# Linear-attention scan: Gram entries taken from the projection stage, 8-token blocks solved with prepared 4x4 inverses, state updates added by VectorE

## The diff under test

In the projection stage TensorE now multiplies each head's keys with themselves (and, for the last 256 tokens, with the queries) in chunks of 128 tokens, one head behind the projections. VectorE cuts the 8x8 diagonal blocks out with a mask, sums them into place, and the Gram entries are stored to DRAM, the key ones scaled by minus beta over 128. In the scan they are loaded with a broadcast over the partitions, 4 transfers of 7 x 128 values a partition for the keys of a super, and one of 4 x 8 x 128 for the queries. The products, the matmuls with ones and ScalarE's copies of the Gram entries are gone. GpSimd multiplies the decays in and inverts the two unit triangular 4x4 blocks of every 8x8 block; with them VectorE solves a block in three products of 128 x 128, three sums over the innermost 4, and one add of 128 x 32. The state updates leave TensorE without the identity products; VectorE adds them from PSUM to the decayed state, in four sums of 128 x 512 a super. The decay table is kept once and not twice, values are loaded into the tile of the right-hand sides, and the filler counts of the query supers are raised. Cut to its core:

```diff
+            def gram(h):
+                pe.wait_ge(kc_done, h + 1)
+                pe.wait_ge(silu_done, conv_no(M * h + MATS.index("q")) + 1)
+                after(pe, gram_cut, 2 * h)
+                kqh = kq[h // HC % 2][:, :, h % HC, :]
+                for f in range(FT):
+                    own = kc[h % 2][:, f * P:(f + 1) * P]
+                    if f < FT - QT:
+                        last = pe.matmul(tp[0][:, f * P:(f + 1) * P], own, own, start=True, stop=True)
+                    else:
+                        both = kqh.rearrange("p (i c) t -> p i c t", c=QSUP)[:, 1:3, 4 * (f - QT):4 * (f - QT) + 4, :]
+                        bank = tp[0][:, QT * P:] if f == FT - QT else tp[1][:, 0:QT * P]
+                        last = pe.matmul(bank, own, both, start=True, stop=True)
+                last.then_inc(gram_mm, 1)
...
+                if h and m == "v":
+                    gram(h - 1)
+            gram(H - 1)
...
+                if m == "a":
+                    act.wait_ge(silu_done, conv_no(M * h) + 1)
+                    after(act, gram_mm, h - 1)
+                    act.activation(kc[h % 2][:, :].rearrange("p (c t) -> p c t", t=SUP), res_of(h, "k"), ACT.Copy).then_inc(kc_done, 1)
...
+            def cut(h):
+                dve.wait_ge(gram_mm, h + 1)
+                if h == 0:
+                    dve.wait_ge(same_done, 3)
+                after(dve, gram_done, h)
+                own = same[:, :, :].rearrange("p b t -> p (b t)")
+                dve.tensor_tensor(gm[:, 0:FT, :], tp[0][:, :].rearrange("p (f t) -> p f t", t=P), mid(own, 1, FT), ALU.mult).then_inc(gram_cut, 1)
+                dve.tensor_tensor(gm[:, FT:, :], tp[1][:, 0:QT * P].rearrange("p (f t) -> p f t", t=P), mid(own, 1, QT), ALU.mult).then_inc(gram_cut, 1)
+            def blocks_of(h):
+                dve.wait_ge(gram_cut, 2 * h + 2)
+                for out, chunks in ((gk[:, 0:FT - QT + 1, h, :], gm[:, 0:FT - QT + 1, :]), (gk[:, FT - 1:, h, :], gm[:, FT:FT + 1, :]),
+                                    (gq[:, :, h, :], gm[:, FT - 1::QT, :])):
+                    ins = dve.tensor_reduce(out, chunks.rearrange("p f (b t) -> p f t b", t=BLK), mybir.AxisListType.X, ALU.add)
+                ins.then_inc(gram_done, 1)
...
-        Dp = two("Dp", [P, NB, N, BLK + 1, BLK + 1])
+        Dp = s_.sb("Dp", [P, NB, N, BLK, BLK + 1])
+        D0 = two("D0", [P, NB, N, BLK + 1])
+        DE = two("DE", [P, NB, N, BLK])
         suf = two("suf", [P, NB + 1, N])
-        KROW = [N * sum(BLK - 1 - i for i in range(s)) for s in range(BLK)]
-        QROW = [N * sum(BLK - i for i in range(s)) for s in range(BLK + 1)]
-        KP, QP = KROW[BLK - 1], QROW[BLK]
-        kk = s_.sb("kk", [P, NB, KP])
-        G = two("G", [P, NB, KP])
-        kq = s_.sb("kq", [P, NB, QP])
-        Gq = two("Gq", [P, NB, QP])
-        tmp = two("tmp", [P, HG, BLK])
+        HB = BLK // 2
+        Gr = s_.sb("Gr", [P, BLK - 1, NB, N, BLK])
+        KN = two("KN", [P, 2, NB, N, HB, HB])
+        KF = two("KF", [P, NB, N, HB, HB])
+        pq = s_.sb("pq", [P, 2 * NB * N, 3])
+        Gq = two("Gq", [P, NB, BLK, N, BLK])
+        tmp = two("tmp", [P, HG, HB, HB])
+        red = two("red", [P, HG, HB])
...
-        K_AT, Q_AT = {1: 0, 2: 1, 4: 2, 5: 3}, {0: 0, 1: 1, 2: 2, 3: 3, 4: 4}
-        def grams(c, p):
-            qs = [("q", c, Q_AT[p])] if p in Q_AT and is_q(c) else []
-            ks = [("k", c + 1, K_AT[p])] if p in K_AT and c < LAST else []
-            return qs + ks
...
-        FILLS, FILLQ = (4, 4, 4, 4, 4, 4, 2, 8), (2, 1, 0, 0, 0, 0, 2, 6)
-        UPDATES = {6: ((0, 0), (0, 1), (0, 2)), 7: ((0, 3), (1, 0)), 0: ((1, 1),), 1: ((1, 2),), 2: ((1, 3),)}
+        FILLS, FILLQ = (4, 4, 4, 4, 4, 4, 2, 8), (3, 3, 3, 3, 3, 3, 2, 6)
...
-            for s in range(BLK - 1):
-                m = BLK - 1 - s
-                ins = eng.tensor_tensor(kk[:, :, KROW[s]:KROW[s + 1]].rearrange("p j (n t) -> p j n t", n=N),
-                                         kbv[:, :, :, s + 1:], kv[:, :, :, s:s + 1].broadcast_to([P, NB, N, m]), ALU.mult)
-            ins.then_inc(kk_done, 1)
...
+            def load_grams(c):
+                after(sp, f_done, c)
+                after(sp, n_step, 12 * (c - 1) + 6)
+                for j in range(NB):
+                    src = gk_d[c:c + 1, j, 1:].rearrange("c t n s -> c t (n s)").broadcast_to([P, BLK - 1, N * BLK])
+                    sp.dma_start(Gr[:, :, j, :, :].rearrange("p t n s -> p t (n s)"), src).then_inc(g_in, 16)
+            def load_values(c):
+                u = c % 2
+                if c >= 2:
+                    for g in range(GR):
+                        sp.wait_ge(chain[g], CHAIN * (c - 1))
+                    after(sp, om_done, BLK * nq(c - 1))
+                sp.dma_start(r[u][:, :, :], v_d[:, c]).then_inc(v_in[u], 16)
+            def load_queries(c):
+                u = c % 2
+                after(sp, o_step, BLK * nq(c - 1))
+                sp.dma_start(Gq[u][:, :, :, :, :], gq_d[c - QSUP:c - QSUP + 1].broadcast_to([P, NB, BLK, N, BLK])).then_inc(gq_in[u], 16)
...
+                if c < LAST:
+                    load_grams(c + 1)
+                    load_values(c + 1)
+                    if is_q(c + 1):
+                        load_queries(c + 1)
...
+            def solve_rows(c):
                 u = c % 2
+                pool.wait_ge(g_in, 16 * NB * (c + 1))
+                pool.wait_ge(dp_step, DP * (c + 1))
+                if c >= 2:
+                    for g in range(GR):
+                        pool.wait_ge(chain[g], CHAIN * (c - 1))
+                n = 12 * c
+                dec = Dp[:, :, :, :, :].rearrange("p j n s t -> p (j n) s t")
+                gram = Gr[:, :, :, :, :].rearrange("p t j n s -> p t (j n) s")
+                for h in range(2):
+                    kn = KN[u][:, h, :, :, :, :].rearrange("p j n t s -> p (j n) t s")
+                    for t in range(1, HB):
+                        at = HB * h + t
+                        pool.tensor_tensor(kn[:, :, t, 0:t], gram[:, at - 1, :, HB * h:at], dec[:, :, HB * h:at, at], ALU.mult).then_inc(n_step, 1)
+                pool.tensor_tensor(KF[u][:, :, :, :, :].rearrange("p j n t s -> p (j n) t s"),
+                                   gram[:, HB - 1:, :, 0:HB].rearrange("p t n s -> p n t s"),
+                                   dec[:, :, 0:HB, HB:BLK].rearrange("p n s t -> p n t s"), ALU.mult).then_inc(f_done, 1)
+                f = KN[u][:, :, :, :, :, :].rearrange("p h j n t s -> p (h j n) (t s)")
+                pool.wait_ge(n_step, n + 6)
+                pool.tensor_tensor(pq[:, :, 0:2], f[:, :, 9:15:5], f[:, :, 4:10:5], ALU.mult).then_inc(n_step, 1)
+                pool.tensor_tensor(pq[:, :, 2:3], f[:, :, 14:15], f[:, :, 8:9], ALU.mult).then_inc(n_step, 1)
+                pool.wait_ge(n_step, n + 8)
+                pool.tensor_tensor(f[:, :, 8:14:5], f[:, :, 8:14:5], pq[:, :, 0:2], ALU.add).then_inc(n_step, 1)
+                pool.tensor_tensor(f[:, :, 12:13], f[:, :, 12:13], pq[:, :, 2:3], ALU.add).then_inc(n_step, 1)
+                pool.wait_ge(n_step, n + 10)
+                pool.tensor_tensor(pq[:, :, 2:3], f[:, :, 13:14], f[:, :, 4:5], ALU.mult).then_inc(n_step, 1)
+                pool.wait_ge(n_step, n + 11)
+                pool.tensor_tensor(f[:, :, 12:13], f[:, :, 12:13], pq[:, :, 2:3], ALU.add).then_inc(n_step, 1)
+            def q_pairs(c):
+                u = c % 2
+                pool.wait_ge(gq_in[u], 16 * (nq(c) // 2 + 1))
                 for s in range(BLK):
+                    f = Gq[u][:, :, s, :, s:]
+                    pool.tensor_tensor(f, f, Dp[:, :, :, s, s + 1:], ALU.mult).then_inc(dq_done, 1)
...
             decays(0)
-            pool.wait_ge(kk_done, 1)
+            solve_rows(0)
+            pool.wait_ge(kb_done, 1)
             keys(pool, 1)
             for c in range(NSUP):
                 if c and is_q(c - 1):
-                    q_pairs(c - 1)
                     o_mult(c - 1)
                 if c < LAST:
                     decays(c + 1)
+                    solve_rows(c + 1)
                 if c < LAST - 1:
                     state_decay(c, 0)
+                    state_decay(c, 1)
                 if c < LAST and is_q(c + 1):
-                    queries(c + 1)
-                if c < LAST - 1:
-                    state_decay(c, 1)
+                    q_pairs(c + 1)
                 if c + 2 < NSUP:
                     keys(pool, c + 2)
-            q_pairs(LAST)
             o_mult(LAST)
...
             def update(c, g, i):
-                if i == 0:
+                if i >= 2:
+                    pe.wait_ge(u_mm[g], ROWS * c + i - 1)
+                elif i:
                     pe.wait_ge(zf[g], NB * (c + 1))
-                elif g == 0 and i == 1:
-                    pe.wait_ge(x_out, x_no(c + 1, XS - 1) + 1)
-                elif i == 1:
-                    pe.wait_ge(s_sum[0], ROWS * c + 3)
+                elif g:
```

(132 more changed lines are left out.)

188 lines of the change are left out of this document (76 added, 112 removed).

## What the kernel has to compute

```python
x = x + 0.5 * ffn(layernorm(x))          # 16-level weights looked up by index, 512 -> 1376 -> 512
x = x + attn(layernorm(x))
x = x + 0.5 * ffn(layernorm(x))

# attn: 16 heads of 128; q, k, v = silu(causal conv of 4 taps(x @ W.T)); a, beta, g = sigmoid(...)
def step(S, inp):                        # for each head, S is 128 x 128
    q_t, k_t, v_t, a_t, b_t = inp
    err = S @ k_t - v_t
    S = S * a_t[:, None] - (b_t * err)[:, None] * k_t[None, :]
    return S, S @ q_t
# o = layernorm over the head's 128, times g, @ Wo.T
```

## The kernel as it stood

| what | value |
|---|---|
| time, median of 3 runs (lowest to highest) | 1362.38 us (1361.25 to 1370.83) |
| the profiled execution | 1353.81 us, span of its slowest core 1351.8 us |
| cores of that execution | 1333.8 to 1351.9 us, granted TensorE clock 0.863 to 0.884 |
| busy: TensorE, VectorE, ScalarE, GpSimd | 82%, 74%, 49%, 42% of the span |
| first and last add of the block solver | 498.3 us and 1209.8 us |

### Profiler output for the unedited kernel

The page is one execution under the profiler, slowest core; times in us unless marked ns, Lnnn a source line. Parts: engine busy times, 40 slices in busy tenths (PEclk is TensorE's granted clock), DMA queues, the critical chain, the costliest instruction groups (busy, mean ns, idle before and its releaser), DMA issues. The chain is left out here.

```text
span 1351.8 us, 17081 instructions; the slowest of 8 cores (1333.8 to 1351.9 us)
## 1 busy us (share of the span) xinstructions
PE 1105.0 (82%) x4491; PEld 673.5 (50%) x4491; DVE 999.6 (74%) x3220; ACT 667.9 (49%) x1730; POOL 574.1 (42%) x667
## 2 busy tenths in 40 slices
PE   1767766599999368999999998888889888657998
PEld 1323322278888325555555555545545545414575
DVE  5999989667777369888888878687986878873310
ACT  7999898356666244554444543453452444311110
POOL 0000000245555175335564455398597588833000
PEclk9777777699999778988889988797996899857999
DMA  3522211038668512211112211102102101007600
GB/s 85 164 71 81 89 63 39 29 106 228 196 200 209 162 41 71 71 71 40 63 40 71 79 68 43 48 32 79 47 32 79 47 33 47 1 1 244 211 0 16
DMA packets 57007, 111.46 MB, mean 82 GB/s; under 512 B 4576, under 2 KB 37696, under 8 KB 52560
## 3 DMA queue, kind: packets, MB, share of 16 engines
q1 hardware_dynamic: 54896, 92.02, 21.5%
q10 hardware_dynamic: 2016, 18.35, 4.1%
HBM read 83.83 MB, written 26.53 MB: 82 GB/s over the span
## 5 line engine op out<-in xcount | busy, mean ns | idle before, releaser
L1161 ACT ACTIVATE sc_X<-sc_pX,sc_mask 64x16 f32<-64x16 f32 (+4 forms) x768 | 138.7, 274 | 88.7 <-PE sc_pC L1042 85.9
L1270 DVE TENSOR_TENSOR sc_pC<-sc_tmp,sc_pC 128x56 f32<-128x56 f32 (+6 forms) x896 | 162.7, 193 | 13.4
L1263 DVE TENSOR_TENSOR sc_tmp<-sc_G,sc_pC 128x56 f32<-128x56 f32 (+6 forms) x896 | 157.3, 185 | 12.6
L933 POOL TENSOR_TENSOR sc_S<-sc_S,sc_Ab 128x1024 f32<-128x1024 f32 x28 | 65.7, 2348 | 194.7 <-issue 173.5
L306 ACT ACTIVATE f_lev<-f_m,f_half_of,f_less 128x1024 uint16<-128x1024 int32 (+2 forms) x102 | 137.3, 1455 | 13.5 <-PE f_po L266 6.9
L257 PE MATMUL f_pgu<-f_xnT,f_lev 128*128 128x512 f32 (+1 forms) x176 | 105.9, 769 | 44.5 <-DVE f_lev L363 44.5
L505 POOL TENSOR_TENSOR pr_wl<-ab_w,pr_wh 128x512 fp32r<-128x512 f32 x80 | 103.1, 1301 | 85.1 <-ACT pr_wh L551 85.1
L1082 PE MATMUL sc_pW<-sc_busy 128*128 128x512 bf16 x378 | 117.9, 441 | 20.5 <-DVE sc_S L1333 20.5
L628 DVE SCALAR_TENSOR_TENSOR pr_y<-pr_pp,pr_cw,pr_y 128x511 f32<-128x511 f32 (+1 forms) x144 | 94.8, 660 | 50.8 <-ACT pr_y L578 47.4
L886 POOL TENSOR_TENSOR sc_Dp<-sc_Dp,sc_a 128x64 f32<-128x64 f32 (+7 forms) x128 | 105.9, 827 | 15.2 <-DMA sc_b<-b_d 6.4
L1246 DVE TENSOR_TENSOR sc_pC<-sc_zt,sc_pC 128x128 f32<-128x128 f32 (+5 forms) x126 | 51.4, 408 | 81.9 <-PE sc_pC L1042 64.8
(11 more groups left out here) (181 smaller groups left out, 2440.6 us busy)
## 6 DMA issues: line engine op xcount, KB each, us to landing
ab_w<-in_W ACTq DMA_DIRECT2D x14, 1280.0 KB, 6.5
sc_Ab<-al_d SPq DMA_DIRECT2D x14, 1024.0 KB, 4.5
sc_b<-b_d SPq DMA_DIRECT2D x16, 512.0 KB, 5.4
f_idx<-in_idx SPq DMA_DIRECT2D x15, 512.0 KB, 4.4
ou_gu<-gu_d SPq DMA_DIRECT2D x1, 5504.0 KB, 40.8
gu_d<-f_lev SPq DMA_DIRECT2D x10, 512.0 KB, 2.9
k_d<-pr_k SPq DMA_DIRECT2D x4, 1024.0 KB, 5.7
v_d<-pr_v SPq DMA_DIRECT2D x4, 1024.0 KB, 8.9
```

The lines of the kernel that those rows point to most:

```text
L1161: ins = act.activation(dst[..., n, :], src[..., n, :], ACT.Copy, scale=mask_[:, n:n + 1])
L1263: dve.tensor_tensor(tmp[g][:, :, 0:m], f, solved(g, c, j)[:, :, s:s + 1].broadcast_to([P, HG, m]), ALU.mult).then_inc(chain[g], 1)
L1270: dve.tensor_tensor(rb, tmp[g][:, :, 0:m], rb, ALU.add).then_inc(chain[g], 1)
```

## On the chip

Run time went down by 5.4%.

The time is 1304.43 us as the median of 4 runs (1289.52 to 1328.08), against 1364.6 us before. By these the kernel gains 72 us; the ratio is 0.9455, with a 95% interval of 0.9401 to 0.951. The profiled execution spans 1287.8 us on its slowest core, 64 us less than the 1351.8 us before.

The account below looks back on a forecast made before the run. VectorE was taken as what most other work in the scan waits for. From 1362 us, 85 us of scan gain came off and 25 us of projections were added: 1302 us, range 1250 to 1350.

Parts of the forecast that it names:

- VectorE's shorter block: Scan solver: 401 us of adds, multiplies and Gram decays leave VectorE, 248 us of new block operations come in.
- The updates' price on VectorE: State updates in the scan: 56 sums at 681 ns add 38 us to VectorE.
- The share given back: Scan: shorter chains hide less of each group's round trip through TensorE and ScalarE, costing a quarter of the gain.
- The strongest way to end slower: Query supers: GpSimd's inversion and late query pairs stall 16 supers 5.5 us each, about 1390 us; slower overall 0.09.
- The projection stage: Projections: TensorE, busy throughout, takes 1.1 to 1.4 us more a head, about 20 us for 16 heads; 25 with the end.
- The last head's cut, sums and store: End of the projections: this work of the last head adds about 5 us.
- the scan's part: Scan: VectorE sheds about 115 us, of which 85 us are left as gain after a quarter is lost.

## Review

### Why the prediction was right, and where its steps missed

1302 us were forecast, 60 us less than before. The medians went from 1364.6 to 1304.4 us, and to 1292.6 us without the two slowest runs of the new kernel, 72 us less. The direction, the range and the main cause were right. That the sum came so close is in part luck, as several of its terms missed by more than the sum did. The steps, one by one:

**VectorE's shorter block is the main cause, and this was shown.** The prediction took VectorE as what the scan waits for, counted 401 us of solver and decay work out and 248 us in, with 0.29 us for a product or sum of 128x128. The trace after has 280 and 290 ns, 241 us in all. With this block order alone put into the old kernel, everything else left, the time fell by 4.4%, from 1369 to about 1308 us: 61 us, beside the 72 us of the whole change. TensorE's granted clock in the scan rose with it, from 0.88 to 0.96, and what part of the 61 us came that way was not separated.

**The updates' price on VectorE was right, their importance was not seen.** 38 us were forecast for the 56 sums, and 38.4 us measured. What the prediction didn't price is what they free: with the old updates put back into the new kernel the time was 1430.9 us, 138 us more. TensorE, in its order, then waits for the state's decay (63 us of waits read from the trace), and VectorE's next super waits behind it. The Trainium skill, in its page "Perfetto Trace Analysis", section "Tensor Engine Instruction (MATMUL, LD_WEIGHTS)", says that VectorE, ScalarE and GpSimd take their instructions strictly in order and that TensorE reorders little: it can pull weight loads ahead of matmuls in flight. These waits agree with it. With the loads of the Gram entries and the values issued earlier, as told below, the old updates cost 46 us.

**The share given back was mis-sized.** The prediction let a quarter of VectorE's 115 us go to the block's round trip through TensorE and ScalarE. In 14 supers compared, VectorE shed 126 us and the time fell by 61 us; over the whole scan of the slowest cores it shed 144 us and the time fell by 70 us. So half was given back. With the shorter block alone in the old kernel it shed 92 us and the time fell by 61 us, a third given back and not far from the forecast; the rest came with the ring told next. And only part of it went where the prediction said: the idle time ahead of the blocks rose from 81.9 to 138.4 us, but 40 us of that went when two loads were issued earlier, with the block's round trip left as it was. TensorE's granted clock fell too, from 0.89 to 0.85 in the supers without queries and to 0.77 in those with them; what this costs was not separated.

**The strongest way to end slower was a real mechanism, and it took part of the gain.** The prediction named GpSimd's inversion, behind a broadcast of 1.8 MB a super, and put it at 5.5 us a super with a small chance, outside its sum. The trace shows the ring: the queue waits for the decays that TensorE turns and ScalarE copies, sends them to DRAM and back, and asks only then for the Gram entries and the values; then come 11 us of GpSimd's products and inversion, then VectorE. Issuing those two loads ahead of the decays, and nothing else, took the kernel from 1292.6 to 1237.5 us. So 55 us, 3.9 us for each of 14 supers, were lost to the order of one queue.

**The projection stage: the matmuls were right, the total was too high.** 20 us for 16 heads were forecast and 20.6 us measured between the first and the last projection matmul. The stage's price in the total was put at 25 us. With the new stage alone in the old kernel the time rose by about 7 us (2 to 12), and in the trace of the new kernel the solver starts 13.8 us later. The last head's cut, sums and store, put at 5 us, didn't show: from the last projection matmul to the solver's first operation it is 48.3 us before and 46.5 us after. And the first projection matmul came 5.0 us sooner, for two reasons that the prediction did not have. The four normalisations took 5.7 us beside GpSimd's subtraction before, and 3.0 us after, where three of them had started before the subtraction did. And TensorE's clock was granted fully there (3.61 us for a product that had taken 6.43 us); why it rose sooner is open.

So on the slowest cores of the two profiled executions the scan's part, forecast at 85 us, came to 70 us in the solver and 8 us behind it, and the projections, forecast at 25 us, came to 14 us: 64 us in all, where 60 were forecast. Too much was expected of the scan and too much of the projections' price, and the two errors cancel.

### What to carry to other kernels

When an engine's work is cut to less than a ring of other engines and transfers takes, the ring sets the time; before such a change, write down for each new load which wait stands ahead of it in its queue, and put loads with old inputs ahead of those that need this step's results. An in-order engine that waits for a late producer passes the lateness on to all behind it, so a trace that blames TensorE may mean GpSimd. Price a part by putting it alone into the old kernel and by taking it alone out of the new one: here the updates were worth 138 or 46 us, depending on the order of two loads.

### What was not expected of the hardware

VectorE's normalisation of 128x512 took 1471 to 1480 ns beside GpSimd's subtraction, and 541 to 546 ns in the feed-forward stage, where GpSimd was idle. The Trainium skill, in its page "GPSIMD Engine Reference", section "Specifications", says that GpSimd and VectorE share SBUF interfaces and contend when VectorE runs in a two-port performance mode or reads two inputs from SBUF. For two inputs the trace agrees: VectorE's four subtractions of two SBUF tiles took 691 to 693 ns each before, with GpSimd idle, and after two of them took 1802 and 1746 ns beside GpSimd and the other two 678 and 680 ns behind it. In which mode the normalisation ran no trace here shows.

TensorE's granted clock in the query supers was 0.77, both in the kernel after and with the loads ahead, and 0.89 before. The fillers in those supers had been raised from 11 to 26; whether more of them would pay was not tried.
